# A Mamba scan with a mixture of experts: Delta as one f32r product, D*u and some sums on other engines

**Trace summary.** The page is one execution under the profiler, slowest core; times in us unless marked ns, Lnnn a source line. Parts: engine busy times, 40 slices in busy tenths (PEclk is TensorE's granted clock), DMA queues, the critical chain, the costliest instruction groups (busy, mean ns, idle before and its releaser), DMA issues.

```text
span 4641.5 us, 91115 instructions
## 1 busy us (share of the span) xinstructions
PE 4110.3 (89%) x25756; PEld 3259.2 (70%) x25756; DVE 4108.8 (89%) x5255; ACT 2877.6 (62%) x4790; POOL 3196.3 (69%) x4886
## 2 busy tenths in 40 slices
PE   3898989988899988899888899898998888998988
PEld 2677777777776777777777777777677776777777
DVE  1989889999899998899998999888998989999898
ACT  3666656666666666666666666666666566666664
POOL 3767767677676677676776766776766767767764
PEclk7999999999999999999999999999999999999999
DMA  1000000000000000000000000000000000000000
GB/s 47 6 10 6 8 9 10 10 7 10 7 10 10 11 6 9 8 11 11 6 11 6 11 10 10 7 8 9 10 10 7 10 6 10 10 11 6 8 3 10
DMA packets 43664, 44.82 MB, mean 10 GB/s; under 512 B 6409, under 2 KB 42770, under 8 KB 43074
## 3 DMA queue, kind: packets, MB, share of 16 engines
q1 hardware_dynamic: 43074, 37.96, 2.6%
HBM read 21.17 MB, written 16.78 MB: 8 GB/s over the span
## 4 chain that ended last, share of the span: by engine, by line
PE 51%; DVE 15%; issue 15%; POOL 8%; ACT 6%; DMA 2%; DVEq 1%; SPq 0%; POOLq 0%; ACTq 0%
PE ps_s L1030 14%; PE ps_h L1148 13%; PE ps_x L1138 12%; DVE h L963 8%; PE ps_f L1030 6%; DVE yT L971 5%; POOL acc L622 3%; POOL xb L609 3%; DMA xin<-in_L_attn_x_dram 2%; PE ps_s L1110 2%; ACT dA L766 1%; PE ps_f L1088 1%; ACT sz L808 1%; POOL wide L564 1%; PE ps_s L1107 1%
## 5 line engine op out<-in xcount | busy, mean ns | idle before, releaser
L963 DVE TENSOR_TENSOR_SCAN h<-dA,state,ps_x 128x512 f32<-128x512 f32 x2048 | 2606.0, 1274 | 422.3 <-PE ps_x L1138 246.1
L609 POOL TENSOR_SCALAR xb<-duT,bc 128x512 f32<-128x512 f32 x2048 | 1426.3, 700 | 713.0 <-PE ps_x L1138 687.1
L1138 PE MATMUL ps_x<-ident,xb 128*128 128x128 f32 x8192 | 1278.5, 280 | 246.4 <-POOL xb L609 226.1
L766 ACT ACTIVATE dA<-dt,A 128x512 f32<-128x512 f32 x2048 | 1439.9, 714 | 79.0 <-DVE h L963 49.1
L1148 PE MATMUL ps_h<-ident,h 128*128 128x128 f32 x8192 | 1289.5, 281 | 175.6 <-DVE h L963 169.0
L1138 PEld LDWEIGHTS ps_x<-ident,xb 128*128 128x128 f32 x8192 | 1017.5, 144 | 562.8 <-issue 259.6
L971 DVE SCALAR_TENSOR_TENSOR yT<-ps_h,bc,yT 128x512 f32<-128x512 f32 x1920 | 1394.1, 726 | 1.2 <-PE ps_h L1148 1.0
L1148 PEld LDWEIGHTS ps_h<-ident,h 128*128 128x128 f32 x8192 | 965.3, 144 | 279.3 <-issue 211.3
L1030 PE MATMUL ps_s<-w_exp,xnT 128*128 128x512 f32 x3072 | 992.8, 432 | 31.3 <-DVE acc L936 31.3
L791 ACT ACTIVATE scaled<-ps_s,gates 128x256 f32<-128x256 f32 x1024 | 476.5, 469 | 463.2 <-PE ps_s L1030 248.6
L622 POOL TENSOR_TENSOR acc<-acc,scaled 128x256 f32<-128x256 f32 x896 | 668.9, 747 | 133.4 <-ACT scaled L791 123.0
(11 more groups left out here) (116 smaller groups left out, 3379.0 us busy)
## 6 DMA issues: line engine op xcount, KB each, us to landing
xin<-in_L_attn_x_dram SPq DMA_DIRECT2D x32, 512.0 KB, 3.8
out_dram<-acc SPq DMA_DIRECT2D x128, 128.0 KB, 1.7
xb<-in_L_attn_in_proj_w_dram SPq DMA_DIRECT2D x1, 1024.0 KB
yT<-in_L_ffn_We_dram SPq DMA_DIRECT2D x1, 1024.0 KB
u<-in_L_ffn_We_dram SPq DMA_DIRECT2D x1, 1024.0 KB
xb<-in_L_attn_fc_w_dram SPq DMA_DIRECT2D x2, 256.0 KB
xb<-n_L_attn_out_proj_w_dram SPq DMA_DIRECT2D x1, 512.0 KB
dA<-in_L_attn_x_proj_w_dram SPq DMA_DIRECT2D x1, 96.0 KB
```

The costliest lines, as they stand in the source:

```text
L609: pool.tensor_scalar(xb[:, n % 2, t, :], duT[:, t, :], bc[:, ck.part, t, R + n:R + n + 1], 1.0, ALU.mult, ALU.mult).then_inc(xb_ready, 1)
L766: act.activation(dA[:, k, :], dt[:, ck.part, k, :], ACT.Exp, scale=A[:, k, n:n + 1]).then_inc(dA_ready, 1)
L963: dve.tensor_tensor_scan(h[:, n % 2, k, :], dA[:, k, :], ps_x[q % 2][:], state[:, slot_before(ck), n, k:k + 1], ALU.mult, ALU.add).then_in ...
L1138: last = pe.transpose(ps_x[q % 2][:, t * P:(t + 1) * P], xb[:, n % 2, t, k * P:(k + 1) * P], ident[:])
```

**Starting point.**

| what | value |
|---|---|
| time, median of 3 runs | 4645.5 us (4645.38 to 4647.15) |
| profiled execution | 4643.32 us, span 4641.5 us |
| mean granted TensorE clock | 0.967 |
| busy share | PE 89%, VectorE (DVE) 89%, GpSimd (POOL) 69%, ScalarE (ACT) 62% |
| chain that ended last, by engine | PE 51%, DVE 15%, issue 15%, POOL 8%, ACT 6%, DMA 2% |
| DVE scan (L963), mean of one | 1274 ns, x2048; idle before them 422.3 us |
| DVE y sum (L971), mean of one | 726 ns, x1920 |
| DVE gating product from PSUM, 128x512 (L929) | 674 ns |
| POOL xb (L609), mean of one | 700 ns, x2048; idle before them 713.0 us |
| ACT scaling of 128x512 from PSUM (L775) | 687 ns |
| POOL sum into acc (L622) | 747 ns |

**Reference program.**

```python
xn = layernorm(x)                                   # x: 8 x 2048 x 256, f32
h = xn @ fc1_w.T + fc1_b
xc, z = split(h @ in_proj_w.T)                      # 512 channels each
u = silu(conv4(xc) + conv_b)
dt_low, Bm, Cm = split(u @ x_proj_w.T)              # 16, 16, 16 columns
dt = softplus(dt_low @ dt_proj_w.T + dt_proj_b)     # Delta
A = -exp(A_log)                                     # 512 x 16
for t in time:                                      # the scan, 16 states a channel
    hstate = exp(dt_t * A) * hstate + (dt_t * u_t) * B_t
    y_t = sum_n hstate[:, n] * C_t[n]
y = (y + u * D) * silu(z)
mamba = (y @ out_proj_w.T) @ fc2_w.T + fc2_b
gates = top2 of softmax(xn @ Wg + bg), normalized   # 8 experts
moe = sum_e gates[e] * (xn @ We[e] + be[e])
out = x + mamba + moe
```

**Patch.** Delta's product: the rows of x_proj and dt_proj are laid three times into one operand of 80 rows (high, high with the rest of the weight, rest of the activation), so that one f32r product over 80 rows takes the place of the plain f32 product over 16 rows; VectorE makes the rest of the activation (xd_split). D*u: ScalarE scales u by D in steps 57 to 60, VectorE adds it to y where it gated before, and GpSimd gates. Seven of the 60 y sums of a chunk are made by ScalarE (scale into y_part) and GpSimd (add). Eight of the 64 xb products go to ScalarE. acc has two buffers and starts from a load of x; xin has one; scaled has four instead of two.

```diff
+N_SCALED = 4
-Q_YG = ((2,), (4,), (5,), (7,))
+Q_YG = ((1,), (2,), (3,), (4,))
-Q_BC = (41,)
+Q_BC = (42,)
+Q_UD = (57, 58, 59, 60)
+Y_POOL = tuple((n, (n - 1) // 2 % 4) for n in range(1, 15, 2))
+XB_ACT = tuple((n, 3) for n in range(16) if n % 2)
...
-        d_diag = sb("d_diag", [P, DT, P])
-        xin = sb("xin", [P, 2, TB, DM])
+        xin = sb("xin", [P, TB, DM])
-        acc = sb("acc", [P, TB, DM])
-        scaled = sb("scaled", [P, 2, DM])
+        xdR = sb("xdR", [XDS, CT], F32R)
+        acc = sb("acc", [P, 2, TB, DM])
+        scaled = sb("scaled", [P, N_SCALED, DM])
+        y_part = sb("y_part", [P, DI])
...
 # sync: loads
             def load(f):
-                for t in range(TB):
-                    if not (f.is_int() and f.index < 2):
-                        wait(sp, *moe_added_at(f.step(-2), t, 0))
-                        apart(sp, passed)
-                sp.dma_start(xin[:, f.part, :, :], x_v[f.index]).then_inc(x_loaded[f.part], 16)
+                wait(sp, norm_chain, f.count(N_NORM))
+                sp.dma_start(xin[:], x_v[f.index]).then_inc(x_loaded, 16)
+            def start_acc(f):
+                for t in range(TB):
+                    wait(sp, out_stored[t], f.count(16, -16))
+                sp.dma_start(acc[:, f.part, :, :], x_v[f.index]).then_inc(acc_loaded, 16)
...
 # GpSimd
+            def gate_y(b, t):
+                pool.wait_ge(yd_ready, b.count(TB, t + 1))
+                pool.wait_ge(sz_ready, b.count(1, 1))
+                cols = slice(t * P, (t + 1) * P)
+                pool.tensor_tensor(wide[:, :, cols], wide[:, :, cols], sz[:, :, cols], ALU.mult).then_inc(yg_ready, 1)
+            def add_part(ck, n, t):
+                i = TB * n + t
+                pool.wait_ge(*h_taken(ck, i))
+                pool.wait_ge(*y_done(ck, i - TB))
+                pool.tensor_tensor(yT[:, t, :], yT[:, t, :], y_part[:],
+                                   ALU.add).then_inc(y_pooled, 1)
...
+                        for i in range(TB, STEPS):
+                            if Y_BY[i] is y_scaled and q == TB + i + 2:
+                                add_part(ck, i // TB, i % TB)
                         add_expert(ck, q)
+                    if has_back:
+                        for t in range(TB):
+                            if q == Q_YG[t][0] + 2:
+                                gate_y(b, t)
...
 # ScalarE
-                    act.copy(xdT[:], bank[0:XD, :]).then_inc(xd_ready, 1)
+                    act.copy(xdR[0:XDS, :], bank[0:XDS, :]).then_inc(xd_ready, 1)
+                    act.copy(xdT, bank[0:BCR, :]).then_inc(xd_ready, 1)
...
+            def scale_y(ck, n, t):
+                i, part = TB * n + t, Y_POOL.index((n, t))
+                act.wait_ge(h_filled, ck.count(STEPS, i + 1))
+                wait(act, y_pooled, ck.count(len(Y_POOL), part))
+                act.activation(y_part[:], ps_h[t % 2][:], ACT.Identity,
+                               scale=bc[:, ck.part, t, C0 - R + n:C0 - R + n + 1]).then_inc(y_scaled, 1)
+            def scale_b(ck, n, t):
+                if (n, t) not in XB_ACT:
+                    return
+                act.wait_ge(duT_ready, ck.count(TB, t + 1))
+                act.wait_ge(bc_ready, ck.count(1, 1))
+                wait(act, x_filled, ck.count(STEPS, DT * (n - 1)))
+                act.activation(xb[:, n % 2, t, :], duT[:, t, :], ACT.Identity,
+                               scale=bc[:, ck.part, t, n:n + 1]).then_inc(xb_act_ready, 1)
...
                         decay(ck, q)
                         if DT <= q < DT + TB:
                             set_y(ck, q - DT)
+                        elif q > DT and Y_BY[q - TB] is y_scaled:
+                            scale_y(ck, q // TB - 1, q % TB)
+                        if q // TB + 1 < NSTATE:
+                            scale_b(ck, q // TB + 1, q % TB)
                     if has_front:
                         front(f, q)
+                        for k in range(DT):
+                            if q == Q_UD[k]:
+                                act.wait_ge(du_ready, f.count(DT, DT))
+                                act.activation(u[:, f.part, k, :], u[:, f.part, k, :], ACT.Identity,
+                                               scale=d_col[:, k:k + 1]).then_inc(ud_ready, 1)
...
 # VectorE
+                if q == Q_XD[-1] + 1:
+                    bank = ps_f[front_bank(f, (XDBL, 0))]
+                    dve.wait_ge(front_filled, f.count(NF, FRONT_AT[(XDBL, 0)] + 1))
+                    dve.wait_ge(xd_ready, f.count(2, 2))
+                    dve.tensor_tensor(xdR[LO0:XDS, :], bank[LO0:XDS, :], xdR[LO0:XDS, :].bitcast(F32), ALU.subtract).then_inc(xd_split, 1)
...
-                        dve.wait_ge(sz_ready, b.count(1, 1))
+                        dve.wait_ge(ud_ready, b.count(DT, DT))
                         cols = slice(t * P, (t + 1) * P)
                         dve.tensor_tensor(wide[:, :, cols], ps_s[bank][:].rearrange("p (k t) -> p k t", k=DT),
-                                          sz[:, :, cols], ALU.mult).then_inc(yg_ready, 1)
+                                          u[:, b.part, :, cols], ALU.add).then_inc(yd_ready, 1)
...
             def add_y(ck, n, t):
                 i = DT * n + t
+                if Y_BY[i] is not y_added:
+                    return
...
 # TensorE
                 elif kind == DELTA:
-                    last = mm(bank[:], w_dt[:, k * P:(k + 1) * P], xdT[0:R, :], 0, 1)
+                    if k == 0:
+                        pe.wait_ge(xd_split, f.count(1, 1))
+                    last = mm(bank[:], w_dt[:, k * P:(k + 1) * P], xdR[0:XDS, :], 0, 1)
...
                 elif kind == YG:
-                    pe.wait_ge(*y_taken(b, STEPS - TB + k))
+                    pe.wait_ge(*y_done(b, STEPS - TB + k))
                     for i in range(DT):
-                        pe.matmul(bank[:, i * P:(i + 1) * P], yT[:, k, i * P:(i + 1) * P], ident[:], start=i == 0,
-                                  stop=False, is_transpose=True, skip_group_check=True)
-                    for i in range(DT):
-                        last = pe.matmul(bank[:, i * P:(i + 1) * P], d_diag[:, i, :], u[:, b.part, i, k * P:(k + 1) * P],
-                                         start=False, stop=i == DT - 1, skip_group_check=True)
+                        last = pe.transpose(bank[:, i * P:(i + 1) * P], yT[:, k, i * P:(i + 1) * P], ident[:])
...
-                wait(pe, *y_taken(ck, i - 2))
+                wait(pe, *h_taken(ck, i - 2))
```

More of the change, by code:

```diff
@@ L234, in mamba_moe_kernel @@
         prep_split = sem("prep_split")
-        x_loaded = [sem(f"x_loaded{i}") for i in range(RATIO)]
+        x_loaded = sem("x_loaded")
+        acc_loaded = sem("acc_loaded")
+        prep_zeroed = sem("prep_zeroed")
         out_stored = [sem(f"out_stored{t}") for t in range(4)]
@@ L254, in mamba_moe_kernel @@
         sz_ready = sem("sz_ready")
+        ud_ready = sem("ud_ready")
+        yd_ready = sem("yd_ready")
         xd_ready = sem("xd_ready")
+        xd_split = sem("xd_split")
         bc_ready = sem("bc_ready")
@@ L264, in mamba_moe_kernel @@
         xb_ready = sem("xb_ready")
+        xb_act_ready = sem("xb_act_ready")
         x_filled = sem("x_filled")
@@ L270, in mamba_moe_kernel @@
         y_set = sem("y_set")
+        y_scaled = sem("y_scaled")
+        y_pooled = sem("y_pooled")
         y_added = sem("y_added")
@@ L298, in turn_xd @@
             for i in range(DT):
-                last = pe.transpose(bank[:, i * XD:(i + 1) * XD], s_xp[:, i * P:(i + 1) * P], ident[0:XD, 0:XD])
+                last = pe.transpose(bank[:, i * XDS:(i + 1) * XDS], s_xp[:, i * P:(i + 1) * P], ident[0:XDS, 0:XDS])
             return last
@@ L303, in turn_dt @@
             for i in range(DT):
-                last = pe.transpose(bank[0:R, i * P:(i + 1) * P], s_dt[:, i, :], ident[:])
+                last = pe.transpose(bank[0:XDS, i * P:(i + 1) * P], s_dt[:, i, :], ident[:])
             return last
@@ L344, in mamba_moe_kernel, with unit @@
         N_PAIR = NE // 2 * TB
+        N_UNIT = 2 * N_PAIR
+        def unit(i, j):
+            return 2 * i + j
         def moe_scaled_at(ck, i, j):
-            return moe_scaled, ck.count(2 * len(MOE_POOL), 2 * MOE_POOL.index(i) + j + 1)
+            return moe_scaled, ck.count(N_UNIT, unit(i, j) + 1)
         def moe_added_at(ck, i, j):
[L352 to L358, removed]
+            return moe_added, ck.count(N_UNIT, unit(i, j) + 1)
         N_TAP = DT * (TAPS - 1)
@@ L362, in mamba_moe_kernel, with y_count, h_taken, y_done @@
         N_GATE = N_TOP2 + N_SHARE
[L363 to L370, removed]
+        N_SUM = STEPS - TB - len(Y_POOL)
+        N_XA = len(XB_ACT)
+        N_XP = STEPS - N_XA
+        Y_BY = [y_set if i < TB else y_scaled if (i // TB, i % TB) in Y_POOL else y_added for i in range(STEPS)]
+        Y_NUMBER = [Y_BY[:i + 1].count(kind) for i, kind in enumerate(Y_BY)]
+        Y_TOTAL = [Y_BY.count(kind) for kind in Y_BY]
```

(73 more changed lines are left out.)

93 lines of the change are left out of this document (52 added, 41 removed).

**Effect.** The kernel needs nearly the same time, 0.45% more.

The changed kernel takes 4665.6 us (4665.48 to 4668.05, five runs) against 4645.38 us before (4644.52 to 4647.15, five runs): 1.0045 times the time before, 95% interval 1.003 to 1.006. It became slower by 20 us, where 115 us less were forecast.

What follows compares the result with a forecast made beforehand. VectorE was taken to bound most of a chunk. Terms -2.2 - 0.5 + 0.7 - 2.5 - 0.6 + 1.2 + 0.3 gave -3.6 us a chunk, -115 us over 32 chunks: 4530 us, range 4420 to 4660.

Steps and rivals of the forecast that it cites:

- the seven y sums moved to ScalarE and GpSimd: Off VectorE's queue: 5.1 us a chunk removed, 2.2 and 0.5 counted as gain; GpSimd's added work in steps 52-60 costs 1.2.
- those of steps 17, 26 and 49: Three of the seven y sums, where VectorE is full (11.93 of 12 us): count whole, -2.2 us a chunk.
- D*u off TensorE: First steps of a chunk, where ps_x is waited for: 2.5 us of 4.3 gained on TensorE counts.
- Delta: TensorE's Delta products: some 2.8 us a chunk removed, 0.6 us counted because VectorE is nearly full in those steps.
- VectorE's split: Splitting x_proj's rows, added to VectorE: about 0.67 us, entered in the sum as +0.7 us a chunk.
- The eight xb products given to ScalarE: 8 xb products off GpSimd, 0.70 us each; two, less two added sums, land in steps 52 to 60: +1.2 us.
- the strongest way to a slower kernel: Last stretch: ScalarE and GpSimd deliver dA and xb late, waits grow 6 us a chunk, about 4720 us; slower 0.17.

**Why the prediction was wrong.**

It forecast 4530 us and a faster kernel; the kernel took 4665.6 us and is 0.45% slower.

- **The main cause: the seven y sums moved to ScalarE and GpSimd cost 93.5 us, more than all the rest of the change gained (75 us).** With them back on VectorE and nothing else changed, the kernel took 4572.1 us. The prediction gave them 1.5 us of gain a chunk (2.7 on VectorE less 1.2 on GpSimd, where two xb products less were counted in); measured are 2.9 us of loss (93.5/32). The step that failed is pricing a saved VectorE instruction by where VectorE is full, and an added GpSimd instruction by its own duration.
- **More than half of it is one instruction.** One of the seven sums stands on GpSimd at step 51, at the entry of a stretch of 15 us in which GpSimd is hardly ever idle, until the last xb of state 14. With that sum back on VectorE the kernel took 4611.5 us, 54 us less; with only its addition moved from GpSimd to VectorE and ScalarE's share left, 4633.6 us. Its 1.27 us became 2.5 us a chunk in steps 52 to 55. First, everything behind it in GpSimd's queue is later. Second, instructions of VectorE and GpSimd that met were longer: VectorE's max for dt took 1.45 us, 0.95 with the sum back on VectorE, and the last xb 1.12 us against 0.69. The Trainium skill ("SBUF — State Buffer", section "Who interferes with whom") says that a VectorE instruction with two SBUF inputs contends with a GpSimd instruction that reads SBUF; these durations agree. Third, and least, the four transposes that the scan waits for took 1.11 us in every chunk, at a granted clock of 0.50 behind a stand of 4.95 us; with the sum back on VectorE the stand is 2.61 us, and they took 0.65 us in 19 of 28 chunks, but 1.11 in 8. The kernel before had a late xb at this place too (a stand of 4.33 us, the same 1.11 us): the rest of the change takes 1.94 us a chunk out of steps 52 to 55, and this one sum puts 2.5 back.
- **Sums moved out of full VectorE steps came back as waits.** The prediction counted those of steps 17, 26 and 49 whole, 0.73 us each, because VectorE is full there (the stretch that it read for this holds steps 18 to 23 only, but the scans of those three steps waited for nothing either). Steps 17 and 18 took 3.66 us before and 3.76 after: ScalarE stands in its queue until h is transposed and delivers the next dA late (0.64 us at step 18). Steps 26 and 49 became 0.30 and 0.40 us shorter. Over the execution the scans waited 200.1 us for dA, 147.0 before the change, and 51.8 with the seven sums back. The Trainium skill ("Perfetto Trace Analysis", section "Optimizing Scalar/DVE Operations") says that with a saturated VectorE, moving work to ScalarE or GpSimd may make sense, and that between VectorE and GpSimd it might not help, for the SBUF read port that they share; here it did not help, and the waits in the two helpers' queues had a large part in that. How the 40 us of the other six sums divide between these waits and GpSimd's sum at step 60 was not isolated.
- **D*u off TensorE was forecast to gain 2.5 us a chunk and costs 0.66.** With the diagonal products back (two of the four diagonal blocks left out and the others used twice, so the same number of products) and the seven sums still moved, the kernel took 4644.6 us, 21 us less. In the first steps of a chunk, where the forecast had put the gain, sparing TensorE is worth 0.14 us (steps 0 to 11). TensorE's shorter jobs only wait for VectorE to empty the y banks (29.2 us in ten chunks; the y transposes now stand in four steps in a row, with two banks), while the scaling of u falls into steps 57 to 60, where ScalarE is full after having stood 8.06 us for GpSimd's last dt*u. Moving these scalings to steps 60 to 63 changed nothing (4665.6 us): dA came earlier, the last xb later.
- **Delta came out as forecast,** -0.6 us a chunk against -0.76 in steps 44 to 47, where no y sum was moved (8.73 to 7.97 us), and VectorE's split for it takes 0.69 us, where 0.7 were counted; both were read from the traces, not run alone.
- **The eight xb products given to ScalarE hardly matter:** with them back on GpSimd the kernel took 4671.2 us.
- **What the forecast named as the strongest way to a slower kernel, dA and xb late, is what happened,** though smaller: over the whole execution the idle time before scans grew by 115 us, 3.6 us a chunk, where it had put 6. Of the time without the moved sums it had no term for steps 52 to 55, which are 1.94 us a chunk shorter than before; D*u has no part in it (11.35 us with its products back, 11.37 without), the xb on ScalarE has 0.68 us as measured beside the moved sums, and which of the rest, the four buffers of scaled or the output sum's two buffers, does the other part stays open.

**What to carry to other kernels.**

Price an instruction that you add to a helping engine at the place in its queue where it stands: find the next product that another engine waits for, and if the helper has no idle time until then, expect the added time to reach the path in full, and more if it makes instructions of two engines meet or lets TensorE's clock fall (here 1.27 us became 2.5). A saved instruction of the full engine counts only if its next operand is there earlier too; an instruction on ScalarE that waits for that step's own product holds back every later one. Inside a full stretch, moving work from step to step gained nothing here: take some of it out.

**What was not expected of the hardware.**

A VectorE sum of two SBUF tiles of 128x512, run in a full stretch of GpSimd, took 0.68 us at its shortest but 1.13 at the median of its 32 runs, so a sum moved from PSUM (0.73 us) to SBUF was slower than what it replaced. And TensorE's clock made a late product later still, though not always by the length of the stand alone: behind 4.95 us the granted clock was 0.50 in every chunk; behind 2.61 us, before the same job in another kernel, it was near 1.00 in 19 of 28 chunks, and the transposes took 0.65 us, but 0.50 in 8, and they took 1.11. One GpSimd sum of 1.27 us a chunk, 41 us in 32 chunks, was worth 54 us, 1.2% of the kernel's time.
